# Local attention: softmax weights divided before the product with the values, and odd heads shifted by half an iteration

**Profile.** One profiled execution on the slowest core, in us unless ns is written; L12 is line 12 of the kernel. 1 busy time (PEld: TensorE's weight loads), 2 busy tenths in 40 slices (PEclk: granted clock), 3 DMA queues, 4 the chain that ended last, 5 costly groups with the idle time before them and its releaser, 6 DMA issues. The chain is left out here.

```text
span 3042.5 us, 51219 instructions
## 1 busy us (share of the span) xinstructions
PE 2278.2 (75%) x19048; PEld 1512.5 (50%) x19048; DVE 1942.1 (64%) x3121; ACT 1299.3 (43%) x2648; POOL 1156.4 (38%) x983
## 2 busy tenths in 40 slices
PE   5776777879677877848777778759678767756886
PEld 4664555554355555422222222349556566745764
DVE  4997777753577773367777677235347554537993
ACT  1111666653466664215556565437223345512211
POOL 3663455520345550013131311171622054338990
PEclk8998999989899998968899898879789868978996
DMA  1003000000000000021111110133210033210000
GB/s 36 1 1 92 15 1 2 1 9 1 32 1 2 2 1 8 6 73 54 33 53 33 56 30 12 44 102 93 65 53 2 2 111 105 61 39 1 1 1 29
DMA packets 92991, 95.97 MB, mean 32 GB/s; under 512 B 14380, under 2 KB 74574, under 8 KB 91726
## 3 DMA queue, kind: packets, MB, share of 16 engines
q1 hardware_dynamic: 62094, 64.81, 7.2%
q0 software_dynamic: 8192, 16.79, 1.9%
q10 hardware_dynamic: 22464, 11.14, 1.2%
HBM read 52.54 MB, written 39.78 MB: 30 GB/s over the span
## 5 line engine op out<-in xcount | busy, mean ns | idle before, releaser
L509 ACT ACTIVATE a_pr<-a_st 128x512 f32<-128x512 f32 (+1 forms) x512 | 267.0, 577 | 231.4 <-PE a_st L401 229.4
L632 DVE TENSOR_REDUCE a_tops<-a_ab 128x8 f32<-128x1024 f32 (+1 forms) x240 | 262.4, 1148 | 126.3 <-PE a_ab L308 122.5
L824 PE MATMUL a_ct_ps<-a_ident,a_pv 128*128 128x128 f32 x2048 | 254.3, 284 | 81.8 <-DVE a_pv L950 81.8
L2306 POOL TENSOR_TENSOR f0w_rnorm<-f0w_clipped,f0w_minus_half 128x16 f32<-128x16 f32 x64 | 185.5, 2899 | 331.4 <-DVE f0w_clipped L2330 331.4
L824 PEld LDWEIGHTS a_ct_ps<-a_ident,a_pv 128*128 128x128 f32 x2048 | 242.8, 198 | 111.4 <-DVE a_pv L950 110.8
L2234 ACT ACTIVATE f0w_ex<-f0w_sv_ps,f0w_shift,f0w_rnorm 128x128 f32<-128x128 f32 x512 | 185.4, 467 | 203.5 <-DVE f0w_shift L2366 203.5
L308 PE MATMUL a_ab<-a_kx,a_qx 48*128 48x128 bf16 (+3 forms) x1152 | 156.3, 301 | 121.7 <-DVE a_tops L632 47.7
L1316 ACT ACTIVATE f_wc<-f_wall 128x772 f32 x170 | 143.6, 847 | 150.7 <-PE f_y_ps L1262 148.6
L401 PE MATMUL a_st<-a_qx,a_kx 51*128 51x512 bf16 (+3 forms) x768 | 198.9, 358 | 3.5 <-ACT a_pr L509 1.7
L417 PE MATMUL a_ob<-a_pr,a_vq 128*32 128x512 f32 (+3 forms) x1536 | 191.8, 574 | 10.6 <-ACT a_osum L483 10.0
L1252 PE MATMUL f_h_ps<-f_xT,f_wc 128*128 128x128 f32 x1360 | 189.5, 285 | 5.6 <-DVE f_xT L1450 5.5
(11 more groups left out here) (331 smaller groups left out, 5338.3 us busy)
## 6 DMA issues: line engine op xcount, KB each, us to landing
a_stacked<-a_part SPq DMA_DIRECT2D x48, 256.0 KB, 3.8
f_xin<-slots_x SPq DMA_DIRECT2D x38, 256.0 KB, 3.2
slots_y<-f_y ACTq DMA_DIRECT2D x38, 256.0 KB, 2.4
f_wall<-in_f_wall SPq DMA_DIRECT2D x2, 3088.0 KB, 11.6
a_kx<-a_stacked SPq DMA_DIRECT2D x32, 192.0 KB, 3.6
a_qx<-a_stacked SPq DMA_DIRECT2D x32, 192.0 KB, 4.8
slots_x<-f0w_zeros SPq DMA_DIRECT2D x1, 3008.0 KB, 16.3
slots_x<-f0w_zeros SPq DMA_DIRECT2D x2, 1216.0 KB, 11.7
```

Of the source, the lines that this page charges most:

```text
L509: nc.scalar.activation(pr[:, i % PRS, e, at:CH], st[:, n % STB, 0:CH - at], ACT.Exp, scale=SCALE8).then_inc(exp_done, 1)
L632: nc.vector.tensor_reduce(out, ab[:, sl, :, 0:cols].rearrange("p j (a n) -> p j a n", n=P), AX.X, ALU.max).then_inc(ab_read["dve"], 1)
L824: mm = nc.tensor.matmul(ct_ps[:, 0:P], pv[:, i % 2, g].rearrange("p h d -> p (h d)"), ident[:], start=g == 0, stop=g == HEADS - 1)
L2306: nc.gpsimd.tensor_tensor(rnorm[:, i % 2], clipped[:, i % 2], minus_half[:], ALU.pow).then_inc(rnorm_ready, 1)
```

**Old kernel.**

- time, median of 3 runs (lowest to highest): 3042.42 us (3030.61 to 3051.52)
- profiled execution: own time, span: 3044.31 us, 3042.5 us
- busy in the span: TensorE, VectorE, ScalarE, GpSimd: 75%, 64%, 43%, 38%
- mean granted TensorE clock: 0.893 of full speed
- square of q and k on ScalarE (L2223): 1.06 us
- sum of squares on VectorE (L2328): 1.22 us
- power -1/2 on GpSimd (L2306): 2.90 us
- rotated sum, unit keys on VectorE (L2349, L2352): 1.23, 0.98 us
- reciprocal, division on VectorE (L2376, L2378): 0.21, 0.69 us
- copy of the keys of the window before on GpSimd (L2286): 0.42 us
- copies of v for the window before on GpSimd (L2295, L2298): 1.30, 0.96 us
- all of ScalarE's work in one block: 7.6 us
- copy of turned weights, one parity, on ScalarE (L2244): 0.59 us
- turn of the output on TensorE, four (L2176): 0.66 us

**Reference program.**

```python
q, k = l2norm(q) * qs, l2norm(k) * ksc
q, k = rotary_xpos(q, k)
# in each window of 64: queries of the window, keys of it and of the one before
sim = jnp.einsum('bhwid,bhwjd->bhwij', bq * 8.0, bk)
sim = jnp.where(mask, -jnp.finfo(sim.dtype).max, sim)
attn = jax.nn.softmax(sim, axis=-1)
out = jnp.einsum('bhwij,bhwjd->bhwid', attn, bv)
x = x + out.transpose(...).reshape(b, n, 512) @ wo
```

**Patch.** The column of ones goes. The exponentials collect the sum of their row themselves (`accum_out`), VectorE inverts the sums (`invert`), and GpSimd multiplies the weights by the inverse (`weigh`) before they are turned. The value products are written with the output already turned (values stationary, weights moving), so that the turn of the output, `turn_o`, is gone. Each of exponentials, inverse, weighing, turning and copying is now called for one parity at a time. For even heads they stand where they stood; odd heads' exponentials come at the end of ScalarE's iteration, and their turning and copy in the next iteration, after TensorE's scores of the next block. On VectorE the sum of the rotated halves and the unit keys (`unit_keys`) are a step of their own, called one iteration later, after the next maxima; the norms come after the store; rotation waits for the square. On GpSimd the inverse norm comes last.

```diff
-v, vmix = s.sb("v", [P, 3, WH, VW]), s.sb("vmix", [P, 2, WH, VW])
+v, vmix = s.sb("v", [P, 3, WH, WD]), s.sb("vmix", [P, 2, WH, WD])
...
+sums, inv = s.sb("sums", [P, 2, 2, PAIRS]), s.sb("inv", [P, 2, 2, PAIRS])
...
-        nc.gpsimd.memset(v[:], 1.0).then_inc(ready, 1)
-        nc.gpsimd.memset(vmix[:], 1.0).then_inc(ready, 1)
...
-        def turn_p(i):
+        def turn_p(i, par):
             sl = i % 2
             if i + 1 < NB:
-                pe.wait_ge(qkt_copied, 2 * i + 4)
-            for par in range(2):
-                pe.wait_ge(ex_ready, 2 * i + par + 1)
-                for j in range(PAIRS):
-                    mm = nc.tensor.transpose(t_ps[:, par, j * P:j * P + P], ex[:, sl, par, j], ident[:])
-                mm.then_inc(pt_full, 1)
+                pe.wait_ge(qkt_copied, 2 * i + 3 + par)
+            pe.wait_ge(weighted, 2 * i + par + 1)
+            for j in range(PAIRS):
+                mm = nc.tensor.transpose(t_ps[:, par, j * P:j * P + P], ex[:, sl, par, j], ident[:])
+            mm.then_inc(pt_full, 1)
...
         def values(i):
...
             pe.wait_ge(vmix_ready, 2 * i + 2)
-            for par in range(2):
-                pe.wait_ge(pt_copied, 2 * i + par + 1)
-                for j in range(PAIRS):
-                    for win, of in ((0, vmix[:, sl]), (1, v[:, i % 3])):
-                        mm = nc.tensor.matmul(sv_ps[rows(win), sl, par, j * VW:j * VW + VW],
-                                              pt[:, sl, par, j, rows(win)], of[:, 2 * j + par], start=True,
-                                              stop=True, skip_group_check=True)
-            mm.then_inc(o_full, 1)
-
-        def turn_o(i):
-            sl = i % 2
-            pe.wait_ge(o_ready, i + 1)
+            pe.wait_ge(pt_copied, 2 * i + 2)
             for j in range(PAIRS):
-                mm = nc.tensor.transpose(sv_ps[:, sl, 0, j * P:j * P + P], o[:, sl, j * P:j * P + P], ident[:])
+                for win, of in ((0, vmix[:, sl]), (1, v[:, i % 3])):
+                    for par in range(2):
+                        mm = nc.tensor.matmul(
+                            sv_ps[WD * par:WD * par + WD, sl, 0, j * P + WINDOW * win:j * P + WINDOW * win + WINDOW],
+                            of[:, 2 * j + par], pt[:, sl, par, j, rows(win)], start=True, stop=True,
+                            skip_group_check=True)
             mm.then_inc(ot_full, 1)
...
         def output(i):
...
             if exists(i):
-                values(i)
+                turn_p(i, 1)
             if exists(i + 3):
...
             if exists(i):
-                turn_o(i)
+                values(i)
             if exists(i + 2):
...
             if exists(i + 1):
-                turn_p(i + 1)
+                turn_p(i + 1, 0)
...
     @block.scalar
     def _(act):
...
-        def exponentials(i):
+        def exponentials(i, par):
             sl = i % 2
...
                 act.wait_ge(pt_full, 2 * i - 2)
-            for par in range(2):
-                act.wait_ge(shift_ready, 2 * i + par + 1)
-                for j in range(PAIRS):
-                    h = 2 * j + par
-                    e = nc.scalar.activation(ex[:, sl, par, j], sv_ps[:, sl, par, j * P:j * P + P], ACT.Exp,
-                                             scale=rnorm[:, sl, h:h + 1], bias=shift[:, sl, par, j:j + 1])
-                e.then_inc(ex_ready, 1)
-
-        def copy_pt(i):
+            act.wait_ge(shift_ready, 2 * i + par + 1)
+            for j in range(PAIRS):
+                h = 2 * j + par
+                e = nc.scalar.activation(ex[:, sl, par, j], sv_ps[:, sl, par, j * P:j * P + P], ACT.Exp,
+                                         scale=rnorm[:, sl, h:h + 1], bias=shift[:, sl, par, j:j + 1],
+                                         accum_out=sums[:, sl, par, j:j + 1])
+            e.then_inc(ex_ready, 1)
+
+        def copy_pt(i, par):
             sl = i % 2
             if i >= 2:
-                act.wait_ge(o_full, i - 1)
-            for par in range(2):
-                act.wait_ge(pt_full, 2 * i + par + 1)
-                nc.scalar.activation(pt[:, sl, par].rearrange("p j n -> p (j n)"), t_ps[:, par],
-                                     ACT.Copy).then_inc(pt_copied, 1)
+                act.wait_ge(ot_full, i - 1)
+            act.wait_ge(pt_full, 2 * i + par + 1)
+            nc.scalar.activation(pt[:, sl, par].rearrange("p j n -> p (j n)"), t_ps[:, par],
+                                 ACT.Copy).then_inc(pt_copied, 1)
...
         def copy_ot(i):
...
         def copy_v(i):
...
             if i >= 3:
-                act.wait_ge(o_full, i - 2)
+                act.wait_ge(ot_full, i - 2)
                 act.wait_ge(vmix_ready, 2 * i - 2)
...
         for i in range(-3, NB):
             if exists(i + 1):
-                exponentials(i + 1)
+                exponentials(i + 1, 0)
+            if exists(i):
+                copy_pt(i, 1)
             if exists(i + 3):
...
             if exists(i + 1):
-                copy_pt(i + 1)
+                exponentials(i + 1, 1)
+                copy_pt(i + 1, 0)
...
     @block.gpsimd
     def _(pool):
...
                 pool.wait_ge(s_full, i - 1)
-            if i >= 1:
-                pool.wait_ge(vmix_ready, 2 * i)
             j = max(i - 1, 0) % 2
...
         def mix_values(i):
...
-            pool.wait_ge(rnorm_ready, min(i + 2, NB))
+            pool.wait_ge(kprev_ready, i + 1)
             pool.wait_ge(v_copied, i + 1)
             if i >= 2:
-                pool.wait_ge(o_full, i - 1)
+                pool.wait_ge(ot_full, i - 1)
             nc.gpsimd.tensor_copy(vmix[0:WINDOW, i % 2, :, 0:WD], v[0:WINDOW, i % 3, :, 0:WD]
...
         def inverse_norm(i):
...
             pool.wait_ge(norm_ready, i + 1)
+            if i >= 1:
+                pool.wait_ge(vmix_ready, 2 * i)
             if i >= 2:
...
+        def weigh(i, par):
+            sl = i % 2
+            pool.wait_ge(inverted, 2 * i + par + 1)
+            pool.wait_ge(vmix_ready, min(2 * i + 2 + 2 * par, 2 * NB))
+            nc.gpsimd.tensor_tensor(ex[:, sl, par], ex[:, sl, par],
+                                    inv[:, sl, par].rearrange("p (j a) -> p j a", a=1)
+                                    .broadcast_to([P, PAIRS, P]), ALU.mult).then_inc(weighted, 1)
+
         for i in range(-3, NB):
+            if exists(i + 1):
+                weigh(i + 1, 0)
             if exists(i + 2):
                 previous_keys(i + 2)
+                mix_values(i + 2)
+            if exists(i + 1):
+                weigh(i + 1, 1)
             if exists(i + 3):
                 inverse_norm(i + 3)
-            if exists(i + 2):
-                mix_values(i + 2)
...
     @block.vector
     def _(dve):
...
         def rotate_straight(i):
...
             proj = qk_ps[:].rearrange("p a (h d) -> p a h d", d=WD)
+            dve.wait_ge(squared, i + 1)
             nc.vector.tensor_tensor(rot_a[:, sl].rearrange("p a (h d) -> p a h d", d=WD), proj,
...
                                     ALU.mult).then_inc(rotated, 1)
+
+        def unit_keys(i):
+            sl = i % 2
             dve.wait_ge(rotated, i * 4 + 3)
...
-        def normalise(i):
+        def invert(i, par):
             sl = i % 2
-            dve.wait_ge(o_full, i + 1)
+            dve.wait_ge(ex_ready, 2 * i + par + 1)
             if i >= 2:
-                dve.wait_ge(ot_full, i - 1)
-            got = sv_ps[:, sl, :, 0:PAIRS * VW].rearrange("p b (c n) -> p b c n", n=VW)
-            nc.vector.reciprocal(inv[:, sl], got[:, :, :, WD]).then_inc(inverted, 1)
-            dve.wait_ge(inverted, i + 1)
-            nc.vector.tensor_tensor(o[:, sl].rearrange("p (c b n) -> p b c n", b=2, n=WD), got[:, :, :, 0:WD],
-                                    inv[:, sl].rearrange("p b (c a) -> p b c a", a=1)
-                                    .broadcast_to([P, 2, PAIRS, WD]), ALU.mult).then_inc(o_ready, 1)
+                dve.wait_ge(weighted, 2 * i - 3 + par)
+            nc.vector.reciprocal(inv[:, sl, par], sums[:, sl, par]).then_inc(inverted, 1)
...
         def store(i):
...
         for i in range(-3, NB):
...
                 tops(i + 1)
-            if exists(i):
-                normalise(i)
+            if exists(i + 2):
+                unit_keys(i + 2)
+            if exists(i + 1):
+                invert(i + 1, 0)
             if exists(i + 3):
-                norms(i + 3)
                 rotate_straight(i + 3)
+                rotate_across(i + 3)
             if exists(i):
...
             if exists(i + 3):
-                rotate_across(i + 3)
+                norms(i + 3)
+            if exists(i + 1):
+                invert(i + 1, 1)
```

More of the change, by code:

```diff
@@ L2027, in window_attention @@
     PAIRS = INNER // P
-    VW = WD + 1
     with ExitStack() as ctx:
@@ L2051, in window_attention @@
         pt = s.sb("pt", [P, 2, 2, PAIRS, P])
-        inv = s.sb("inv", [P, 2, 2, PAIRS])
-        o, ot = s.sb("o", [P, 2, INNER]), s.sb("ot", [P, 2, PAIRS, P])
```

(6 more changed lines are left out.)

**Predicted.** A loop across engines bounds local attention, 64 blocks of 11.06 us; the new loop, 6.2 us plus twice 2.2 to 2.65, takes about 11.1, so the gain is given back: 3045 us, range 2995 to 3085.

**After the run.** Run time went down by 2.9%.

The changed kernel took 2955.63 us (2952.57 to 2962.51, 4 runs) against 3046.97 us before (4 runs, one more than in the table of before): a ratio of 0.971, 95% interval 0.967 to 0.976, so 91 us or 3% faster. The profiled execution took 2952.57 us with a span of 2950.7 us.

What follows compares the result with a forecast made beforehand.

Steps and rivals of the forecast that it cites:

- the old loop: Local attention, kernel before: loop over ScalarE, VectorE and GpSimd, from eight exponentials to the next maxima, 11.06 us a block.
- A loop sets the period, and the change breaks it: Local attention: no engine is full; square after four exponentials and keys normalised one iteration later break the 11.06 us loop.
- The 2.90 us power is in that loop: GpSimd's power, 2.90 us, was counted in the old loop between the square's sum over heads and the unit keys.
- Four exponentials with sums cost 2.2 to 2.65 us: ScalarE: each exponential also sums its row, the 0.19 us read added whole, so four cost 4 x 0.55 to 4 x 0.66.
- The sum of the new loop: Expected new loop per block: about 6.2 us without exponentials, plus twice 2.2 to 2.65, gives 10.6 to 11.5 us.
- The loop that was named: Odd exponentials, reciprocal, maxima, even exponentials, odd heads' copy, value products, q and k turns, q, k, v copies: about 11.1 us.
- If the reads hide in the next exponential, 10.2 us: Faster case on ScalarE: accumulator reads hidden in the next exponential make 10.2 us a block possible, 2987 us; faster 0.30.
- ScalarE's work per block rises from 7.6 to 9.7-10.6 us: ScalarE in each local attention block: collecting row sums was to raise its work from 7.6 to 9.7-10.6 us.
- What TensorE and VectorE lose: Per block, VectorE loses the 0.69 us scaling of the output and TensorE four turns of it, 0.66 us.
- The odd heads' shift: The square was to follow four exponentials instead of eight, one of two things said to break the old loop.

**Why the prediction was wrong.**

The prediction was 3045 us, no change, with a range from 2995; measured were 2956 us, 91 us or 3% faster than before. The main cause of the gain is the later call of the rotated sum and the unit keys (the keys scaled by their inverse norm) on VectorE: that reordering alone, made in the kernel before, took it from 3046.6 to 2954.3 us and a block from 11.06 to 9.77 us. The other parts cancel: sums collected by the exponentials lengthen the loop from 9.77 to 10.49 us, the odd heads' shift shortens it to 9.58. The prediction saw that the old loop would break, and gave the gain back by charging too much for the sums.

- **"A loop sets the period, and the change breaks it."** Right, and it is the main effect: in the kernel before, VectorE's wait for the square, 2.29 us a block, was the hole into which 2.2 us of its own work (1.23 for the rotated sum, 0.98 for the unit keys) could be moved.
- **"The 2.90 us power is in that loop."** Wrong. The power (the inverse norms on GpSimd) ended 0.94 us before the unit keys began, which waited for VectorE's earlier instructions instead. The loop was VectorE's program order from the sum of squares to the maxima, 6.24 us without a gap. With the keys moved back to their old place in the changed kernel the same order, now 7.10 us with the odd heads' reciprocal in it, held it at 11.66 us a block or more, 3159 us, though only four exponentials were left ahead of the square.
- **"Four exponentials with sums cost 2.2 to 2.65 us."** This is the step that failed, a mis-sized term. The read of the sum, 0.19 us by its duration, had been added whole to each exponential, because the busy time of such reads in the trace before (1.6 us, the count times the mean) seemed to show no overlap. It cannot show one: the reads of the changed kernel have the same busy time, count times mean, and yet they overlap. Measured from start to start, an exponential with its read takes 0.44 us and one without 0.36: the read starts while the exponential is still in its pipeline, and the next exponential starts while the read is. Four cost 1.76 us. When the changed kernel's exponentials collected no sums, the period fell by 0.37 us; when the eight of the kernel before did, it rose by 0.73: 0.09 each both times.
- **The sum of the new loop.** 6.2 us for the rest and twice the exponentials gave 10.6 to 11.5. With twice 1.76 the same sum gives 9.7, against a measured 9.58: 64 x (11.06 - 9.7) = 87 us, where 91 were measured. That it then comes so close is partly luck. The loop that was named (odd exponentials, reciprocal, maxima) is 0.34 us short of the one that binds, which runs through TensorE from the value products to the scores; the two share the maxima, even exponentials, copy, value products and turns. So the named loop takes 9.24 us, and its rest 5.7, not 6.2.
- **"If the reads hide in the next exponential, 10.2 us."** By the prediction's own sum, hidden reads leave 8 x 0.36 = 2.9 us of exponentials and so 6.2 + 2.9 = 9.1 us, not 10.2. The faster side of the range was drawn too near for that reason; the measured 9.58 lies between full hiding and the charge.
- **"ScalarE's work per block rises from 7.6 to 9.7-10.6 us."** With the prediction's own price it would be 7.6 - 2.9 + 4.4 to 5.3, or 9.1 to 10.0. Counted in the same way, with each group of four exponentials at 1.76 us, it is 8.2 us; the busy time itself, in which overlaps count once, is 7.8 us (113.81 of 140 us, from 360 to 500 us of the span, times 9.58).
- **What TensorE and VectorE lose.** The prediction gave the missing turn (0.66 us) and division (0.69 us) no weight of their own in the sum, and that holds. The kernel before with nothing but the rotated sum and the unit keys moved, which still has both, takes 9.77 us a block; the changed kernel with the odd heads put back behind the even ones, which has neither, takes 10.49, and the difference is 8 x 0.09 us of sums.
- **The odd heads' shift.** The prediction gave it as one of two things that break the loop. In this kernel it is worth 66 us (3021.6 to 2955.6), of which 64 x 0.91 = 58 us are the common period and the rest blocks of 11.1 to 11.5 us that vanish. With the shift kept and the keys moved back, the kernel took 3159 us, more than before the change; the shift alone, without the sums, was not run.

**What to carry to other kernels.**

Where an engine works without a gap between a wait and what the next stage needs, look at its program order before the chain of data: work in that stretch which nothing needs yet can go to where the same engine waits, and here moving 2.2 us into a 2.3 us hole was worth 3% of the kernel. Price an added instruction by the distance between starts in a row of such instructions, not by its own duration, which overlaps its neighbours on both sides. And check whether a part of a change that seems to give its name to it carries the gain, by making the other parts alone.

**What the runs showed of the hardware.**

GpSimd's copies of v took 1.30 and 0.96 us beside VectorE's rotated sum and unit keys, and 0.60 and 0.61 us once VectorE's order alone had been changed, so that they ran while it was idle or at its maxima; the unit keys themselves went from 0.98 to 0.69 us. The Trainium skill's page "SBUF — State Buffer", section "SBUF: two separate sides", says that a VectorE operation with both inputs in SBUF and a GpSimd operation that reads SBUF exclude each other for a whole instruction, and that the one which starts first goes on. For the copies the trace agrees: the rotated sum and the unit keys have both inputs in SBUF, the maxima read PSUM, and the rotated sum, which had started 0.39 us before the copy, kept its 1.23 us. For the power it does not: in the changed kernel the rotated sum started 0.86 us into GpSimd's power, which also reads SBUF, and both took what they take alone, 1.22 and 2.91 us (1.22 and 2.90 where only VectorE's order had been changed).

TensorE's clock was granted in full, 1.00 (the 2.4 GHz level), from 340 to 580 us of the span in the loops before and after, and fell in the runs whose loop made it wait longer. It was 0.66 on average over 5 us after two nearly idle microseconds (the kernel before with sums collected), 0.68 over 3 us after 0.38 of 2 us busy (the changed kernel with the odd heads put back), and 0.57 over 4 us after a stretch with 0.60 of 3 us busy (the changed kernel with the keys moved back), so that part of these stretches ran at the 1.2 GHz level. The blocks in which these falls lie took 12.64 instead of 11.79 us, 11.41 instead of 10.49, and 13.28 instead of 11.66. That the waits brought the clock down is read from what came before it; no run changed the waits alone.
